# Each pair of token scatters waits for a count of VectorE's split activations

## The diff under test

In the loop over the 14 blocks, GpSimd waits ahead of each pair of scatters for a further count of h_split: 6 + floor(3 i / 2) for block i, from 6 for the first to 25 for the last. A shared tile adds 4 to that count; 5 to 8 belong to the second tile, and 25 to 28 to the seventh and last. Nothing else is changed: the wait for 20 and the weight split stand behind the loop as before.

```diff
             pool.wait_ge(slot_made, 1)
             pool.wait_ge(z_done, 16 * ZEROS)
             for i in range(NT):
+                pool.wait_ge(h_split, NF // 2 + 2 + 3 * i // 2)
                 for j in range(2):
                     pool.indirect_dma_start(x_sent[:, :], bass.IndirectOffsetOnAxis(ap=slots[:, j, i:i + 1], axis=0),
                                             xpair[:, i], None).then_inc(scattered, 16)
```

## The computation

```python
x = x + tanh(g_xattn) * attention(layernorm(x), ctx, group_prob, mask)
normed = hidden * rsqrt(mean(hidden ** 2) + 1e-8) * norm_weight          # hidden = layernorm(x)
shared = maximum(normed @ sw1 + sb1, 0) @ sw2 + sb2                      # 256 -> 1024 -> 256
probs = sigmoid(flat @ router_w.T)                                       # 8 experts
scores, idx = top_k(probs, 2)
w = scores / (sum(scores) + 1e-6)
...
h = maximum(einsum('td,edh->teh', flat, ew1) + eb1, 0)
eo = einsum('teh,eho->teo', h, ew2) + eb2
routed = einsum('te,teo->to', comb, eo)                                  # comb holds w at idx
x = x + tanh(g_ffn) * (shared + routed)
```

## Baseline

| what | us |
|---|---|
| time, median of 3 executions (lowest to highest) | 702.15 (700.11 to 705.59) |
| the profiled execution's own time | 706.58 |
| its span | 704.8 |
| TensorE matmuls busy | 594.5 (84%) |
| VectorE busy | 434.7 (62%) |
| ScalarE busy | 430.6 (61%) |
| GpSimd busy | 293.2 (42%) |
| the 28 token scatters start, first to last | 399.6 to 437.2 |

### One profiled run, no edit

One profiled execution on the slowest core, in us unless ns is written; L12 is line 12 of the kernel. 1 busy time (PEld: TensorE's weight loads), 2 busy tenths in 40 slices (PEclk: granted clock), 3 DMA queues, 4 the chain that ended last, 5 costly groups with the idle time before them and its releaser, 6 DMA issues. The chain is left out here.

```text
span 704.8 us, 18998 instructions
## 1 busy us (share of the span) xinstructions
PE 594.5 (84%) x6006; PEld 494.6 (70%) x6006; DVE 434.7 (62%) x1190; ACT 430.6 (61%) x1072; POOL 293.2 (42%) x327
## 2 busy tenths in 40 slices
PE   2689999999999999999748983999989789996960
PEld 1457777787777777887537871888878678785850
DVE  6858778887877787788595650444534344524427
ACT  3468888888888888888607731465574364662530
POOL 7303344443344333455620286123375463654320
PEclk9799999999999999999975995899999999998995
DMA  8535567765555565632050042032625616433218
GB/s 217 148 85 137 139 150 194 193 187 134 131 134 134 138 138 140 149 82 67 1 179 2 24 150 98 0 89 75 180 53 142 166 37 173 128 75 97 61 48 310
DMA packets 106392, 84.27 MB, mean 120 GB/s; under 512 B 42535, under 2 KB 100133, under 8 KB 106222
## 3 DMA queue, kind: packets, MB, share of 16 engines
q1 hardware_dynamic: 103374, 75.59, 41.7%
q0 software_dynamic: 2976, 8.16, 3.5%
HBM read 50.45 MB, written 28.30 MB: 112 GB/s over the span
## 5 line engine op out<-in xcount | busy, mean ns | idle before, releaser
L950 PE MATMUL ps<-ident,probs 112*125 112x112 f32 x768 | 192.6, 277 | 2.5 <-POOL probs L546 1.4
L751 ACT ACTIVATE probs<-probs,negmax 112x375 f32<-112x375 f32 x256 | 154.9, 608 | 25.9 <-DVE negmax L1246 25.8
L801 ACT ACTIVATE arena<-ps,b 128x256 f32<-128x256 f32 x192 | 79.2, 463 | 142.1 <-PE ps L1084 128.0
L1097 PE MATMUL ps<-w,arena 128*128 128x256 f16 x1152 | 139.0, 281 | 26.1 <-DVE arena L1387 16.5
L950 PEld LDWEIGHTS ps<-ident,probs 112*125 112x125 f32 x768 | 138.9, 188 | 23.6 <-issue 7.4
L1097 PEld LDWEIGHTS ps<-w,arena 128*128 128x128 f16 x1152 | 114.8, 101 | 49.0 <-issue 29.9
L1246 DVE CUSTOM_DVE_ANT_0 probs<-ps,neg 112x375 f32<-112x375 f32 x256 | 137.0, 537 | 12.1 <-issue 9.8
L546 POOL TENSOR_TENSOR probs<-probs,gp_in 112x375 f32<-112x375 f32 x64 | 58.5, 915 | 181.2 <-ACT probs L751 181.2
L1253 DVE TENSOR_TENSOR arena<-ps,gpT 125x336 f32<-125x336 f32 x192 | 96.9, 505 | 46.4 <-PE ps L950 45.8
L1387 DVE TENSOR_TENSOR arena<-arena 128x512 f16<-128x512 f32 x96 | 73.9, 788 | 71.0 <-ACT arena L806 60.9
L1084 PE MATMUL ps<-probs,w 128*128 x816 | 92.1, 273 | 0.8 <-issue 0.4
(11 more groups left out here) (169 smaller groups left out, 820.1 us busy)
## 6 DMA issues: line engine op xcount, KB each, us to landing
k_scratch<-kT SPq DMA_DIRECT2D x96, 93.8 KB
kst<-k_scratch SPq DMA_DIRECT2D x64, 140.6 KB, 3.6
w1s<-in_L_ffn_ew_dram SPq DMA_DIRECT2D x8, 1024.0 KB
w2s<-in_L_ffn_ew_dram SPq DMA_DIRECT2D x8, 1024.0 KB
x_sent<-y_sb SPq DMA_DIRECT2D x12, 516.0 KB, 5.2
ctx_in<-in_ctx_dram SPq DMA_DIRECT2D x16, 375.0 KB
arena<-y_back SPq DMA_DIRECT2D x7, 512.0 KB, 7.0
q_scratch<-qT SPq DMA_DIRECT2D x24, 112.0 KB
```

What stands on the lines that cost most here:

```text
L751: act.activation(probs[:, n % PROBS], probs[:, n % PROBS], ACT.Exp, bias=negmax[:, p, n:n + 1], scale=-1.0, accum_out=rowsum[:, p, ORDER[n ...
L801: act.activation(hid32[:, f], ps[:, f // 2 % 4, f % 2 * TILE:(f % 2 + 1) * TILE], ACT.Relu, bias=b1[:, f, e:e + 1]).then_inc(h_relu, 1)
L950: mm = pe.transpose(ps[0:KP, PT[n % 2], c * S:(c + 1) * S], probs[:, n % PROBS, c * KP:(c + 1) * KP], ident[0:S, 0:S])
L1097: mm = pe.matmul(ps[:, 4 + a, 0:D], hid[:, u, f, a * P:(a + 1) * P], w2[:, p, w, f], start=(f == 0 and j == 0), stop=(f == NF - 1 and j == 2))
```

## Measured

Change in run time: -0.38%.

| | before | after |
|---|---|---|
| median of 42 executions, us | 702.78 (700.11 to 709.79) | 700.44 (696.79 to 706.76) |
| the profiled execution's own time, us | 706.58 | 700.96 |
| its span, us | 704.8 | 699.1 |

The ratio of after to before is 0.9962, with a 95% interval of 0.9946 to 0.9978: 1.5 to 3.8 us faster. The two profiled executions differ by more, 5.6 us, since that of before lies 3.8 us above the median of its kernel and that of after 0.5 us. One execution of the kernel with four pairs a tile, further down, took 3206.62 us and is left out of every comparison.

A forecast was written before the change was run, and what follows sets the result against it. The prediction held that TensorE should bound the shared expert but was held up during the scatters. Its terms, -19.2 us recovered and +9.6 us of delay at the end, summed to -9.6 us: 693 us, range 686 to 707.

The forecast's parts named there:

- the recovered time: Shared expert under the scatters: spacing the pairs lets the other engines go on, and 19.2 us come back.
- TensorE's wait behind the shared expert: Turn to the first routed tile: TensorE would wait 9.6 us, where it waited 0.16 us.
- That dense scatters hold up TensorE, VectorE and ScalarE: Shared expert, 424 to 438 us: the dense run of scatter DMAs was taken to hold the engines up, costing about 19.2 us.
- one long tile: Fourth shared tile: 29.7 us beside dense scatters against 10.5 us for the fifth without; about 19.2 us, all on the path.
- one pair of scatters every 3.9 us: Shared expert: a pair for every 1.5 splits, at 10.5 us for 4 splits; the pair takes 2.4 us of that.
- the delay at the end: End of the shared expert: last pair waits for the last tile's first split; 2.4 + 14.3 - 7.1 = 9.6 us.
- 14.3 us: Behind the last pair: from the weight split's start to the landing that lets the second transposed load start.
- The strongest way to the other side: Shared expert: any scatter in flight holds engines up, 19.2 us stay, delay adds, about 712 us; no separate chance given.

The follow-up runs named there:

- the kernel with four pairs a tile: The kernel after, with the waits rising by one count for each pair instead of one and a half (6 to 19): 692.78 us, median of three executions.

## Afterwards

### Why the prediction was wrong

The prediction said 693 us, -9.6 us in all. The kernel became faster, by 2.3 us, to 700.44 us. Three terms make up the difference: the recovered time was 1.9 us less than predicted, TensorE's wait behind the shared expert 3.2 us more, and 2.3 us came on top that the prediction left out.

**That dense scatters hold up TensorE, VectorE and ScalarE was right, and its size nearly.** The prediction took all 19.2 us of one long tile for recovered. Against six times the 10.48 us of an undisturbed tile, the last six shared tiles lost 20.6 us before and 3.3 us after, so 17.3 us came back. The prediction had one pair of scatters every 3.9 us; but VectorE's four splits of a tile start 1.4 us apart and then pause, so up to six scatters still follow one another without a pause, and there tiles take up to 11.9 us instead of 10.5. With the late last pair kept and the other pairs dense again the kernel took 717.28 us against 700.44, so the spacing itself is worth 16.8 us in time.

**The step that failed is the size of the delay at the end.** The last pair of scatters waits for VectorE's first split of the last shared tile; behind it come the split of a weight on GpSimd, that weight's next load, and the transposed load of the first routed tile. The prediction summed 2.4 us for the last pair and 14.3 us for the weight split and the loads behind it, less 7.1 us of TensorE's remaining work, to 9.6 us. TensorE waited 12.94 us, and with the slower products behind the wait the end cost 15 us. From the end of VectorE's first split of the last tile (453.92) to the start of the first routed tile (473.52) it took 19.6 us, not 16.7, and TensorE had 6.7 us of work left beside it instead of 7.1. Of the 2.9 us more, 2.6 are in the 14.3 us, which became 16.9 (456.42 to 473.30). That span was read where GpSimd split beside a mid-stage tile; now it falls on the end of the stage, where VectorE splits a weight of its own. One GpSimd subtraction of 1.15 us then took 3.26 us: it started 0.05 us behind VectorE's subtraction of 2.29 us. The Trainium skill ("SBUF — State Buffer", section "SBUF: two separate sides") says that a VectorE operation with two SBUF inputs and a GpSimd operation that reads SBUF share a pair of ports, which the first to start holds for its whole length. The trace agrees: 3.26 us is 2.29 plus about 1.0, near the 1.15 that the subtraction takes alone.

**A term was missing: what TensorE's idling costs behind it.** From 466 to 476 us, in the wait and the first 2.5 us of products behind it, the granted clock was 0.50, the level of 1.2 GHz; from 476 to 481 us it was 0.77 on the mean, and then 1.00. The first 48 products of the routed experts took 7.73 us instead of 5.42, another 2.3 us. The Trainium skill ("TensorE: Matmul & The Clock Gate", section "Part 1: The HAM clock gate") says that an idle TensorE is put to 1.2 GHz, half of its 2.4; the trace agrees, with a granted clock of 0.50 behind the wait.

**The sum as measured** is -17.3 + 12.8 + 2.3 = -2.2 us, against -2.3 us between the medians. That they agree so closely is partly luck, as the terms come from one execution of each kernel, and the spans of these two differ by 5.7 us: another 3.5 us lie ahead of the second shared tile and in the routed experts, and no run ties them to the change. So the main cause of the small gain: the spacing gives 17 us back, and the same count that spaces the pairs puts the last of them, and with it the weight split and the first routed load, behind the end of the shared expert, which costs 15 us. Two runs show it from both sides. With dense pairs and only the last one held to its late count, the kernel took 717.28 us, 13.75 more than before. With the spacing kept and the weight split taken out from behind the last pair, TensorE's wait fell from 12.94 to 1.25 us and the time to 693.06 us.

**The strongest way to the other side**, that any scatter in flight holds the engines up, was refuted: 28 scatters stand beside the shared expert after as before, and 3.3 us were lost instead of 20.6. What holds the engines up in a dense run stays open; the prediction said that the profile doesn't name it, and no run here does.

### What to carry to other kernels

When work is spread out to relieve a stage, ask what stands behind its last piece in the same engine's program. Here a weight split and, through it, the first load of the next stage waited for the last pair of scatters, and the delay at the turn ate nearly all of the gain. With counts that ended earlier, one more for each pair instead of one and a half, the kernel lost more in the tiles (8.7 us against 3.3) and was still 7.7 us faster (692.78 us, of three executions, against 700.44), as TensorE didn't wait at the turn. A wait for a count also spaces work only as evenly as the count rises: here it rose by four within some 5 us and then stood still. A term read from one place in the trace is only good for another if the same neighbours run beside it there.

### What the runs showed of the hardware

A dense run of GpSimd's indirect DMAs slows the issue of TensorE, VectorE and ScalarE, although the profile shows nothing that they wait for and the DMA engines are far from full. The waits of the kernel before in the shared expert (engine, line, what ended the wait: us in total, times, longest):

```profile
PEld ps L1097 <- issue: 15.7, 13, 2.0
...
DVE arena L1387 <- issue: 9.2, 2, 8.5
ACT arena L801 <- issue: 7.7, 1, 7.7
```

And the DMA view of the kernel before from 417 to 443 us, in 40 slices of 0.65 us (busy tenths, then GB/s):

```profile
DMA  5050505050605141423232232414150505000000
GB/s 203 0 203 0 203 0 203 0 203 0 216 0 203 38 165 44 159 76 127 95 108 102 102 133 70 146 57 165 38 191 13 197 6 203 0 0 0 0 0 0
```

While TensorE, VectorE and ScalarE stood at "issue", the scatters moved some 100 GB/s on the mean; in the first 8 us they moved 203 GB/s or a little more in every other slice and nothing between. The busiest slice of the DMA engines shows a 6, that is under seven tenths. It isn't there from the start: from 396 to 410 us, with six dense scatters and the start of a seventh, TensorE lost nothing (14.00 us busy of 14.00). Nor is it the loading of instructions, as far as the queues show it: in the stall of the kernel whose pairs are dense but for a late last one (419 to 446 us) only the queue of the scatters moved packets, none of those that carry instructions. The Trainium skill ("SBUF — State Buffer", section "SBUF: two separate sides") says that a DMA can't be slowed by a compute operation, nor the other way round. The hold-up here is in the issue of instructions rather than in an operation's length (VectorE's split behind the 8.5 us took 0.69 us, as elsewhere), so it need not be SBUF where they meet; where they do no run here shows.

The second surprise is what a GpSimd operation does to VectorE: with the weight split beside them, twelve operations that take 4.84 us took 9.75. It goes the other way too: in the same kernel with the late last pair, a GpSimd cast of 0.61 us that started while a VectorE subtraction was running took 2.67 us.
